# Loads of an eight-core transformer kernel reordered on SyncE's queue, with new instruction orders for four engines

### What is the reference?

```python
def _L0_xattn_ref(queries, keys, values, ...):
    q = (queries @ wq_w + wq_b).reshape(B, S, H, DK).transpose(0, 2, 1, 3)
    k_ext = concatenate([keys @ wk_w + wk_b, mk])
    v_ext = concatenate([values @ wv_w + wv_b, mv])
    ...
    attn = softmax(einsum('bhsd,bhtd->bhst', q, k) / sqrt(DK))
    return einsum('bhst,bhtd->bhsd', attn, v)... @ wo_w + wo_b

def step(carry, xs):                      # layer 1, one token after the other
    r = decay * r + kt * vt
    inp = (qt * r).reshape(B, D) @ Wi.T + bi
    gate = sigmoid(inp @ Wg.T + bg)
    state = tanh((gate * state + (1 - gate) * inp) @ A.T + inp @ Bm.T)
    return (r, state), state @ Wo.T + bo

x = x + tanh(g_xattn[0]) * _L0_xattn_ref(_layernorm(x), ctx_1024, ctx_1024, ...)
x = x + tanh(g_ffn[0]) * _L0_ffn_ref(_layernorm(x), ...)
x = x + tanh(g_xattn[1]) * _L1_xattn_ref(_layernorm(x), ctx_1024, ctx_1024, ...)
x = x + tanh(g_ffn[1]) * _L1_ffn_ref(_layernorm(x), ...)
```

### Which lines change?

The load of `ctx_k` moves from ScalarE to SyncE, behind that of `x`. The loads of `wo` and of the second half of `mv` are issued after three scores instead of one, and those of `signs` and `bo0` after four instead of three. The four lists are new: the same stages in another order, with other counts of `warm` (26 become 19 at the start). In VectorE's list `mask`, which fills both score banks, goes from the front to behind the first layer norm. In ScalarE's list `xt0` goes to the front. Of the lists the beginnings are shown, and of TensorE's the end too.

```diff
 PE_ORDER = """
-warm:0,26 kp:0 kp:1 kp:2 tr0 vp:0 qp:0 kp:3 vp:1 qp:1 sc:0 qp:2 vp:2 sc:1 qp:3 vp:3 sc:2 kp:4 vp:4 tp:0 qp:4 sc:3 ou:0 kp:5 vp:5 tp:1 qp:5 sc:4 ou:1
-tp:2 kp:6 vp:6 qp:6 sc:5 ou:2 sc:6 tp:3 kp:7 vp:7 qp:7 tp:4 ou:3 sc:7 pj:0 tp:5 pj:1 sc:8 ou:4 pj:2 tp:6 pj:3 ou:5 pj:4 tp:7 ou:6 pj:5 ou:7 pj:6 pj:7
...
-st:51 dn:3,0 G:8,0 st:52 dn:4,0 Th:5,0 st:53 G:0,1 lg:1 st:54 U:0,1 st:55 Th:6,0 dn:5,0 st:56 Th:7,0 dn:6,0 st:57 Th:8,0 G:1,1 st:58 U:1,1 st:59 G:2,1
-st:60 dn:7,0 Th:0,1 st:61 U:2,1 st:62 Th:1,1 dn:8,0 st:63 G:3,1 ro:2 U:3,1 G:4,1 dn:0,1 Th:2,1 T2:2 dn:1,1 G:0,2 Th:3,1 lg:2 U:0,2 G:1,2 dn:2,1 U:1,2
-Th:4,1 G:2,2 dn:3,1 U:2,2 dn:4,1 G:3,2 Th:0,2 U:3,2 Th:1,2 warm:1,1 Th:2,2 dn:0,2 G:4,2 dn:1,2 Th:3,2 dn:2,2 Th:4,2 dn:3,2 dn:4,2
+warm:0,19 tr0 kp:0 kp:1 qp:0 kp:2 vp:0 qp:1 sc:0 qp:2 vp:1 kp:3 qp:3 sc:1 sc:2 vp:2 kp:4 tp:0 qp:4 sc:3 ou:0 kp:5 qp:5 tp:1 vp:3 sc:4 ou:1 tp:2 vp:4
+kp:6 qp:6 vp:5 tp:3 sc:5 sc:6 ou:2 vp:6 tp:4 kp:7 qp:7 vp:7 ou:3 sc:7 sc:8 tp:5 ou:4 pj:0 pj:1 tp:6 ou:5 pj:2 tp:7 ou:6 pj:3 pj:4 ou:7 pj:5 pj:6 pj:7
+sc:9 sc:10 T0:0 tp:8 L1:0,0 L1:1,0 L1:2,0 L1:3,0 L2:0,0 L2:1,0 L2:2,0 sc:11 L2:3,0 L2:4,0 L2:5,0 L2:6,0 L2:7,0 tp:9 L3:0,0 L3:1,0 ou:8 sc:12 tp:10
...
+st:56 G:8,0 dn:4,0 st:57 Th:7,0 dn:5,0 st:58 dn:6,0 st:59 G:0,1 U:0,1 G:1,1 Th:8,0 st:60 U:1,1 st:61 G:2,1 U:2,1 Th:0,1 st:62 dn:7,0 Th:1,1 st:63
+dn:8,0 ro:2 G:3,1 U:3,1 dn:0,1 T2:2 Th:2,1 G:4,1 dn:1,1 G:0,2 U:0,2 lg:2 Th:3,1 Th:4,1 G:1,2 U:1,2 dn:2,1 G:2,2 U:2,2 dn:3,1 dn:4,1 G:3,2 U:3,2 Th:0,2
+Th:1,2 G:4,2 dn:0,2 dn:1,2 Th:2,2 Th:3,2 warm:1,1 Th:4,2 dn:2,2 dn:3,2 dn:4,2
 """
 DVE_ORDER = """
-mask ls:0,0 la:0,0 le:0,0 ln:0,0 fsc:0 lm:0,0 xn:0,0 fsc:1 qcols vev:0 vev:1 mx:0 fsc:2 vev:2 rc:0 vev:3 mx:1 pc:0 rc:1 mx:2 vev:4 fsc:3 mx:3 rc:2
...
+ls:0,0 la:0,0 le:0,0 ln:0,0 lm:0,0 xn:0,0 qcols fsc:0 mask vev:0 mx:0 rc:0 vev:1 mx:1 fsc:1 pc:0 rc:1 fsc:2 mx:2 fsc:3 mx:3 vev:2 rc:2 fsc:4 pc:1
...
 """
 ACT_ORDER = """
-kev:0 xt0 kev:1 qev:0 kev:2 qev:1 kev:3 qev:2 ex:0,0 ex:0,1 qev:3 ex:1,0 ex:1,1 qev:4 kev:4 ex:2,0 ex:2,1 ex:3,0 oe:0 kev:5 qev:5 oe:1 ex:3,1 ex:4,0
...
+xt0 kev:0 qev:0 kev:1 kev:2 qev:1 qev:2 ex:0,0 ex:0,1 kev:3 qev:3 ex:1,0 gates ex:1,1 qev:4 kev:4 oe:0 ex:2,0 ex:2,1 kev:5 ex:3,0 qev:5 ex:3,1 ex:4,0
...
 """
 POOL_ORDER = """
-pow0 sta:0 nm:0,0 nm:0,1 nm:1,0 nm:1,1 nm:2,0 nm:2,1 sta:1 nm:3,0 sta:2 nm:3,1 nm:4,0 nm:4,1 fk:0 nm:5,0 nm:5,1 nm:6,0 nm:6,1 bo0:0 nm:7,0 nm:7,1
...
+pow0 nm:0,0 nm:0,1 nm:1,0 nm:1,1 nm:2,0 nm:2,1 nm:3,0 nm:3,1 nm:4,0 nm:4,1 fk:0 nm:5,0 bo0:0 nm:5,1 sta:0 bo0:1 nm:6,0 nm:6,1 nm:7,0 nm:7,1 bo1 fk:1
...
 """

@@ -321,6 +321,7 @@
             @block.sync
             def _(sp):
                 sp.dma_start(x_tok[:].rearrange("p h d -> p (h d)"), a["x"]).then_inc(s_x, 16)
+                sp.dma_start(ctx_k[:], a["ctx_k"]).then_inc(s_ctx_k, 16)
                 sp.dma_start(q_mk[0][:], a["q_mk0"]).then_inc(s_q_mk[0], 16)
                 sp.dma_start(v_w[0][:], a["v0"]).then_inc(s_v_w[0], 16)
                 sp.dma_start(q_mk[1][:], a["q_mk1"]).then_inc(s_q_mk[1], 16)
@@ -330,10 +331,10 @@
                 sp.dma_start(q_mk[2][:], a["q_mk2"]).then_inc(s_q_mk[2], 16)
                 sp.dma_start(v_w[2][:], a["v2"]).then_inc(s_v_w[2], 16)
 
-                sp.wait_ge(s_s, 1)
+                sp.wait_ge(s_s, 3)
                 sp.dma_start(wo[:], a["wo"]).then_inc(s_wo, 16)
                 sp.dma_start(mv[:, MVCUTS[1]], a["mv"][:, MVCUTS[1]]).then_inc(s_mv[1], 16)
-                sp.wait_ge(s_s, 3)
+                sp.wait_ge(s_s, 4)
                 sp.dma_start(signs[:], a["signs"]).then_inc(s_signs, 16)
                 sp.dma_start(bo0[:], a["bo0"].partition_broadcast(P)).then_inc(s_bo0, 16)
                 sp.wait_ge(s_s, 5)
@@ -502,7 +503,6 @@
                         act.wait_ge(s_dn, k - BUF + 1)
                     nc.scalar.copy(h_t[0:rows, k % BUF, 0:w], B_HT[k % 2][0:rows, 0:w]).wait_op(s_ht, k + 1, GE).then_inc(s_hc, 1)
 
-                act.dma_start(ctx_k[:], a["ctx_k"]).then_inc(s_ctx_k, 16)
 
                 nc.scalar.activation(spare[:], minus_half[:], ACT.Tanh).wait_op(s_const, 1, GE)
                 act.wait_ge(s_ctx_k, 16)
```

More of the change, by code:

```diff
@@ L74 @@
 PE_ORDER = """
-warm:0,26 kp:0 kp:1 kp:2 tr0 vp:0 qp:0 kp:3 vp:1 qp:1 sc:0 qp:2 vp:2 sc:1 qp:3 vp:3 sc:2 kp:4 vp:4 tp:0 qp:4 sc:3 ou:0 kp:5 vp:5 tp:1 qp:5 sc:4 ou:1
-tp:2 kp:6 vp:6 qp:6 sc:5 ou:2 sc:6 tp:3 kp:7 vp:7 qp:7 tp:4 ou:3 sc:7 pj:0 tp:5 pj:1 sc:8 ou:4 pj:2 tp:6 pj:3 ou:5 pj:4 tp:7 ou:6 pj:5 ou:7 pj:6 pj:7
-sc:9 sc:10 T0:0 tp:8 L1:0,0 L1:1,0 L1:2,0 L2:0,0 L1:3,0 L2:1,0 L2:2,0 tp:9 L2:3,0 L2:4,0 L2:5,0 L2:6,0 L3:0,0 L2:7,0 sc:11 L3:1,0 sc:12 ou:8 tp:10
-sc:13 ou:9 T1:0 sc:14 Wi:0 tp:11 Bm:0 Wg:0 ou:10 pj:8 Zd:0 tp:12 pj:9 st:1 ou:11 st:2 sc:15 st:3 tp:13 pj:10 st:4 ou:12 st:5 tp:14 pj:11 st:6 ou:13
@@ L79 @@
[L79 to L82, removed]
@@ L83 @@
-st:36 U:0,0 warm:1,1 st:37 G:1,0 warm:1,1 st:38 U:1,0 warm:1,1 st:39 warm:1,1 G:2,0 st:40 U:2,0 warm:1,1 st:41 warm:1,1 G:3,0 st:42 Th:0,0 U:3,0 st:43
-Th:1,0 G:4,0 st:44 U:4,0 dn:0,0 st:45 G:5,0 Th:2,0 st:46 U:5,0 Th:3,0 st:47 G:6,0 Th:4,0 st:48 U:6,0 ro:1 st:49 G:7,0 dn:1,0 st:50 U:7,0 dn:2,0 T2:1
-st:51 dn:3,0 G:8,0 st:52 dn:4,0 Th:5,0 st:53 G:0,1 lg:1 st:54 U:0,1 st:55 Th:6,0 dn:5,0 st:56 Th:7,0 dn:6,0 st:57 Th:8,0 G:1,1 st:58 U:1,1 st:59 G:2,1
-st:60 dn:7,0 Th:0,1 st:61 U:2,1 st:62 Th:1,1 dn:8,0 st:63 G:3,1 ro:2 U:3,1 G:4,1 dn:0,1 Th:2,1 T2:2 dn:1,1 G:0,2 Th:3,1 lg:2 U:0,2 G:1,2 dn:2,1 U:1,2
@@ new lines @@
+ou:9 sc:13 T1:0 sc:14 Wi:0 tp:11 Bm:0 Wg:0 ou:10 tp:12 Zd:0 sc:15 st:1 ou:11 st:2 pj:8 pj:9 st:3 tp:13 pj:10 st:4 ou:12 st:5 tp:14 pj:11 st:6 ou:13
+st:7 tp:15 st:8 ou:14 st:9 pj:12 pj:13 st:10 ou:15 st:11 pj:14 pj:15 st:12 warm:1,4 st:13 warm:1,4 st:14 T0:1 warm:1,3 st:15 L1:0,1 L1:1,1 L1:2,1
+st:16 L1:3,1 L2:0,1 st:17 L2:1,1 st:18 L2:2,1 L2:3,1 st:19 L2:4,1 st:20 L2:5,1 L2:6,1 st:21 L2:7,1 L3:0,1 st:22 L3:1,1 st:23 warm:1,5 st:24 warm:1,4
+st:25 warm:1,5 st:26 warm:1,2 T1:1 warm:1,1 st:27 warm:1,1 Wi:1 warm:1,1 st:28 warm:1,1 Bm:1 warm:1,1 st:29 Wg:1 warm:1,3 st:30 warm:1,2 Zd:1 st:31
@@ new lines @@
+warm:1,3 ro:0 st:32 warm:1,5 st:33 warm:1,4 st:34 T2:0 warm:1,2 st:35 lg:0 G:0,0 st:36 U:0,0 warm:1,1 st:37 G:1,0 warm:1,1 st:38 U:1,0 warm:1,1 st:39
+G:2,0 st:40 U:2,0 warm:1,1 st:41 G:3,0 st:42 U:3,0 warm:1,1 st:43 G:4,0 st:44 Th:0,0 U:4,0 st:45 Th:1,0 G:5,0 st:46 Th:2,0 U:5,0 st:47 dn:0,0 Th:3,0
+st:48 ro:1 st:49 G:6,0 Th:4,0 st:50 U:6,0 warm:1,1 st:51 dn:1,0 warm:1,1 st:52 G:7,0 Th:5,0 st:53 U:7,0 T2:1 st:54 Th:6,0 dn:2,0 st:55 dn:3,0 lg:1
+st:56 G:8,0 dn:4,0 st:57 Th:7,0 dn:5,0 st:58 dn:6,0 st:59 G:0,1 U:0,1 G:1,1 Th:8,0 st:60 U:1,1 st:61 G:2,1 U:2,1 Th:0,1 st:62 dn:7,0 Th:1,1 st:63
@@ L88 @@
+dn:8,0 ro:2 G:3,1 U:3,1 dn:0,1 T2:2 Th:2,1 G:4,1 dn:1,1 G:0,2 U:0,2 lg:2 Th:3,1 Th:4,1 G:1,2 U:1,2 dn:2,1 G:2,2 U:2,2 dn:3,1 dn:4,1 G:3,2 U:3,2 Th:0,2
+Th:1,2 G:4,2 dn:0,2 dn:1,2 Th:2,2 Th:3,2 warm:1,1 Th:4,2 dn:2,2 dn:3,2 dn:4,2
 """
 DVE_ORDER = """
-mask ls:0,0 la:0,0 le:0,0 ln:0,0 fsc:0 lm:0,0 xn:0,0 fsc:1 qcols vev:0 vev:1 mx:0 fsc:2 vev:2 rc:0 vev:3 mx:1 pc:0 rc:1 mx:2 vev:4 fsc:3 mx:3 rc:2
-pc:1 mx:4 vev:5 rc:3 pc:2 rc:4 fsc:4 mx:5 vev:6 pc:3 rc:5 vev:7 mx:6 pc:4 mx:7 rc:6 fsd:0 pc:5 fsd:1 fsd:2 rc:7 mx:8 halfa:0 pc:6 rc:8 pc:7 res0:0
@@ L92 @@
[L92 to L99, removed]
@@ L100 @@
-up:2,1 res3:0 uq:2,1 res2:2 ls:3,2 rt:9,1 la:3,2 xc:3,2 up:3,1 le:3,2 uq:3,1 xf:2 rs:2,1 ln:3,2 rt:10,1 rt:11,1 up:4,1 lm:3,2 rs:0,2 rt:12,1 rs:1,2
-uq:4,1 rt:0,2 rs:2,2 rt:1,2 rt:2,2 rt:3,2 up:0,2 rt:4,2 uq:0,2 rt:5,2 rt:6,2 rt:7,2 up:1,2 rt:8,2 uq:1,2 rt:9,2 up:2,2 uq:2,2 rt:10,2 rt:11,2 res3:1
-up:3,2 uq:3,2 up:4,2 uq:4,2 rt:12,2 res3:2
+ls:0,0 la:0,0 le:0,0 ln:0,0 lm:0,0 xn:0,0 qcols fsc:0 mask vev:0 mx:0 rc:0 vev:1 mx:1 fsc:1 pc:0 rc:1 fsc:2 mx:2 fsc:3 mx:3 vev:2 rc:2 fsc:4 pc:1
+vev:3 mx:4 rc:3 fsd:0 fsd:1 pc:2 vev:4 vev:5 rc:4 pc:3 mx:5 fsd:2 mx:6 vev:6 rc:5 pc:4 vev:7 rc:6 mx:7 pc:5 rc:7 mx:8 pc:6 pc:7 rc:8 res0:0 ls:1,0
@@ new lines @@
+la:1,0 xc:1,0 mx:9 pc:8 mx:10 rc:9 le:1,0 ln:1,0 lm:1,0 fsx:0 rc:10 mx:11 scan pc:9 halfa:1 res1:0 halfa:0 ls:2,0 la:2,0 le:2,0 mx:12 ln:2,0 rc:11
+lm:2,0 xn:2,0 pc:10 ret:0 rc:12 mx:13 pc:11 dr:0 mx:14 rc:13 gd:0 pc:12 gd:1 mx:15 gd:2 rc:14 gd:3 pc:13 gd:4 gd:5 rc:15 pc:14 gd:6 gd:7 gd:8 pc:15
+gd:9 gd:10 gd:11 res0:1 gd:12 ls:1,1 la:1,1 gd:13 xc:1,1 gd:14 le:1,1 gd:15 ln:1,1 lm:1,1 gd:16 gd:17 gd:18 gd:19 gd:20 gd:21 gd:22 fsx:1 res1:1 gd:23
+ls:2,1 la:2,1 le:2,1 gd:24 ln:2,1 gd:25 lm:2,1 xn:2,1 gd:26 ret:1 gd:27 gd:28 gd:29 dr:1 gd:30 gd:31 res2:0 gd:32 ls:3,0 la:3,0 gd:33 le:3,0 xc:3,0
@@ new lines @@
+gd:34 xf:0 ln:3,0 lm:3,0 gd:35 rs:0,0 rs:1,0 gd:36 rt:0,0 rt:1,0 gd:37 rt:2,0 rt:3,0 up:0,0 gd:38 uq:0,0 rt:4,0 gd:39 rt:5,0 up:1,0 gd:40 uq:1,0
+rt:6,0 gd:41 rt:7,0 up:2,0 rt:8,0 gd:42 uq:2,0 gd:43 up:3,0 gd:44 uq:3,0 gd:45 gd:46 up:4,0 uq:4,0 gd:47 gd:48 res2:1 gd:49 ls:3,1 up:5,0 la:3,1 gd:50
+rt:9,0 uq:5,0 gd:51 le:3,1 rt:10,0 xc:3,1 up:6,0 gd:52 uq:6,0 ln:3,1 rt:11,0 gd:53 gd:54 lm:3,1 rs:2,0 xf:1 up:7,0 rs:0,1 gd:55 rt:12,0 uq:7,0 gd:56
```

(22 more changed lines are left out.)

### What does the profiler show before the change?

One profiled execution on the slowest core, in us unless ns is written; L12 is line 12 of the kernel. 1 busy time (PEld: TensorE's weight loads), 2 busy tenths in 40 slices (PEclk: granted clock), 3 DMA queues, 4 the chain that ended last, 5 costly groups with the idle time before them and its releaser, 6 DMA issues.

```text
span 133.6 us, 4068 instructions; the slowest of 8 cores (130.0 to 133.6 us)
## 1 busy us (share of the span) xinstructions
PE 124.0 (93%) x1458; PEld 101.4 (76%) x1458; DVE 74.4 (56%) x308; ACT 61.2 (46%) x224; POOL 41.9 (31%) x74
## 2 busy tenths in 40 slices
PE   4999959999998899999999999999999999999992
PEld 4977848787876887798879987888788976755560
DVE  3344570577928339856342235276666866598752
ACT  4025680889864337656234222323364454434340
POOL 2200335094994433576001001020441501150510
PEclk9999996899999999999999999999999999999999
DMA  2999970131713506920000000001000000000000
GB/s 76 273 234 271 273 203 19 37 88 37 201 39 71 170 0 116 255 110 2 5 0 2 0 5 2 0 0 43 1 0 0 0 5 0 2 20 5 0 10 12
DMA packets 5043, 8.64 MB, mean 65 GB/s; under 512 B 736, under 2 KB 1824, under 8 KB 5024
## 3 DMA queue, kind: packets, MB, share of 16 engines
q1 hardware_dynamic: 4880, 7.98, 22.3%
q10 hardware_dynamic: 144, 0.41, 0.9%
HBM read 8.12 MB, written 0.13 MB: 62 GB/s over the span
## 4 chain that ended last, share of the span: by engine, by line
PE 79%; DVE 8%; issue 6%; ACT 3%; POOLq 1%; POOL 0%; DVEq 0%; ACTq 0%
PE bank L946 9%; PE bank L783 9%; PE bank L913 6%; PE score L971 6%; PE bank L848 6%; PE bank L864 5%; PE score L836 5%; PE bank L1037 4%; PE score L974 4%; PE bank L879 3%; PE bank L807 3%; PE bank L816 3%; PE bank L797 3%; PE bank L869 3%; PE score L1010 2%
## 5 line engine op out<-in xcount | busy, mean ns | idle before, releaser
L369 POOL TENSOR_TENSOR prob<-prob,inv_sum 128x256 f32<-128x256 f32 x32 | 19.1, 615 | 25.1 <-DVE inv_sum L584 24.9
L483 ACT ACTIVATE state<-bank 128x4 f32<-128x4 f32 x64 | 11.1, 173 | 29.3 <-PE bank L946 28.8
L946 PEld LDWEIGHTS bank<-gated,half_a 128*128 128x128 f32 x126 | 18.8, 189 | 6.0 <-DVE gated L681 4.5
L681 DVE SCALAR_TENSOR_TENSOR gated<-bank,state 128x4 f32<-128x4 f32 x63 | 10.1, 160 | 21.7 <-ACT state L483 20.9
L946 PE MATMUL bank<-gated,half_a 128*128 128x4 f32 x126 | 21.5, 241 | 0.1
L783 PE MATMUL bank<-ident 128*128 128x128 f32 x92 | 18.6, 320 | 1.8 <-POOL ident L421 1.8
L446 ACT ACTIVATE prob<-score,row_min 128x256 f32<-128x256 f32 x32 | 14.9, 471 | 7.6 <-PE bank L848 4.7
L415 POOL TENSOR_TENSOR hid<-gu,chosen 128x256 f32<-128x256 f32 x16 | 9.8, 615 | 25.3 <-DVE chosen L724 15.5
L364 POOL TENSOR_TENSOR rstd<-mean_var,minus_half 128x1 f32<-128x1 f32 (+1 forms) x8 | 4.6, 573 | 35.5 <-DVE mean_var L547 35.5
L783 PEld LDWEIGHTS bank<-ident 128*128 128x128 f32 x92 | 14.3, 179 | 1.9 <-issue 1.8
L589 DVE COPY pt<-bank 128x512 f32<-128x512 f32 x16 | 11.0, 688 | 5.9 <-PE bank L848 5.3
(11 more groups left out here) (136 smaller groups left out, 225.3 us busy)
## 6 DMA issues: line engine op xcount, KB each, us to landing
expert<-in_gate_w SPq DMA_DIRECT2D x4, 256.0 KB, 3.7
expert<-in_up_w SPq DMA_DIRECT2D x4, 256.0 KB, 4.5
expert<-in_down_w SPq DMA_DIRECT2D x4, 256.0 KB, 4.2
...
```

Of the source, the lines that this page charges most:

```text
L369: nc.gpsimd.tensor_tensor(pb, pb, inv_sum[:, i % 2, e:e + 1].to_broadcast([P, KW]), ALU.mult).wait_op(s_inv, i + 1, GE).then_inc(s_pn, 1)
L483: nc.scalar.activation(of_step(state[:, h, :], t), of_step(B_Z[h][:, 0:TH], t), ACT.Tanh).wait_op(s_z, t + 1, GE).then_inc(s_st, 1)
L946: nc.tensor.matmul(of_step(B_Z[t // SH][:, 0:TH], t), half_a[:, 0, :], gated[:, (t - 1) % 2, :], start=False, stop=True, skip_group_check= ...
```

### What were the times without the change?

| | before |
|---|---|
| time, median of 3 (lowest to highest) | 134.0 us (133.49 to 134.29) |
| time of the profiled execution | 135.11 us |
| its span, slowest core (core 1) | 133.6 us |
| spans of cores 0 to 7 | 130.2, 133.6, 130.9, 132.1, 130.0, 131.7, 131.7, 130.8 us |
| busy in core 1: TensorE / VectorE / ScalarE / GpSimd | 93% / 56% / 46% / 31% |
| chain that ended last | PE 79%, DVE 8%, issue 6%, ACT 3% |

### Did it help?

Slower: a run takes 4.5% more time than it did.

| | after |
|---|---|
| time, median of 10 (lowest to highest) | 139.84 us (139.41 to 141.04) |
| kernel before beside it, median of 10 | 134.47 us |
| ratio after to before | 1.0449, 95% interval 1.0395 to 1.0503 |
| time of the profiled execution | 140.11 us |
| its span, slowest core (core 5) | 138.6 us |

What follows compares the result with a forecast made beforehand. The prediction took TensorE to bound the kernel, with the slowest core setting the time. From 134.0 us it took 1.0 for earlier x and 0.3 for dropped transposes, and added 0.2 for the new order: about 132.9 us, range 131.3 to 134.6.

Steps and rivals of the forecast that it cites:

- TensorE bounds the kernel: Whole kernel: after the start TensorE hardly idles, so a microsecond it loses early is carried to the end.
- the slowest core sets the time: Whole kernel: profiled spans differ by 3.6 us between cores of equal work, through load landing times and TensorE stalls.
- `x` would land earlier and alike on all cores: Start: with the context behind it, x lands nearer 2.7 us than 3.6, giving late cores about 1.0 us.
- The orders behind the start: Steps and experts: same work in a new order, one expert product more after the last step, 0.2 us lost.
- holding some loads back is worth nothing: Later transfers: holding loads back moves their traffic rather than removing it; nothing was counted.
- took the clock for granted: TensorE: a lower clock was considered only with waiting, as on core 1 (0.64 for 4 us, some 1.4 us more).
- Its strongest way to the other side: Start: late x idles TensorE 3.7 us after 19 warm transposes; 1.2 us more, clock another 1.4; slower had chance 0.23.

### Why was the prediction wrong?

The prediction was 132.9 us, 1.1 us less than before; the kernel took 139.84 us. The main cause of the measured outcome is a fall of TensorE's granted clock from 1.00 to 0.81 (about 1.95 GHz) between 11 and 12 us, on at least four of the eight cores in every execution, which lasts to the end of the kernel. With the same instructions and zeros in three projection weights the clock stayed full and the kernel took 129.66 us; with the true weights it took 139.84 us, 10.2 us more. Against the 134.47 us before, the change is thus a gain of some 4.8 us in its orders and loads, and a loss of some 10.2 us by the clock. The 129.66 us are of another attention, but of the same instruction stream, and the cores agree: with zeros they spanned 125.1 to 130.0 us, and the cores of the changed kernel that kept the full clock with the true weights 125.2 to 131.4 us.

The Trainium skill, "TensorE: Matmul & The Clock Gate", section "Seeing it yourself", describes a peak-current limiter that takes TensorE to 13/16 of its clock once three cores of a die run dense matmuls, and that depends on the data. The traces agree on the level (0.81) and on the data (none of the five executions with zeros fell). They differ on its reach: it is said to take the whole die, and here cores 0 and 1 ran at 1.00 with cores 2 and 3 at 0.83 in one execution. That a current limit is at work is the page's reading; the runs here show the level, that it lasts, and that it depends on the operands.

Point by point:

- That TensorE bounds the kernel, and that the slowest core sets the time, was right, and it is why a clock that is 19% lower on four to eight cores decides the time.
- That `x` would land earlier and alike on all cores was right, and more than counted: VectorE began on it at 3.4 to 3.8 us on all cores, against 4.8 to 6.7 us before. The load took 2.2 to 2.6 us, less than the 2.7 us it was compared with. But this was booked as 1.0 us at the end, and with the load order alone the kernel took 134.63 us, no gain (ratio 0.9994, 0.9948 to 1.0041). TensorE lost it again between 14 and 20 us; in one core it had waited 1.5 us for value weights just before. At full clock some 1.0 us may be left of it in the whole change, an estimate: 130.68 us with the new orders behind the start alone, 129.66 us with everything new and zeros in the weights.
- The orders behind the start were booked as 0.2 us lost, by counting the work left after the last step. This term was wrong in sign and size: with the new orders behind the start alone the kernel took 130.68 us, a ratio of 0.976. In one core the recurrence passed in 56.97 us from its first step to its last instead of 58.98, and what follows the last step took 16.5 us instead of 17.4, although one expert product more lies there. The prediction had counted the products left after the steps, and not looked at how the other work is placed between them. This miss alone would have made the forecast too high; it is not why the kernel became slower.
- That holding some loads back is worth nothing was not tested by itself: no kernel had that edit alone, and none had the new start and the early `x` without it.
- The step that failed above all, and put the time outside the forecast: the prediction took the clock for granted as long as TensorE stays busy, and saw danger only in idle time. Its strongest way to the other side, 136.6 us by a long idle time after the 19 warm transposes, was another mechanism. That one exists: with the new lists and the context still on ScalarE's queue one core idled 4.3 us and ran at 0.50 until nearly 16 us, yet that kernel took 132.75 us. In the changed kernel the idle time was below 1 us, and with 26 warm transposes instead of 19 it took 140.24 us just the same.

Which part of the change makes the fall certain was taken apart as far as this: the lists without the load order, 132.75 us, never fell so; the load order without the lists, 134.63 us, never; the loads and late lists of the changed kernel with the start of before fell in one of four executions; with the new start it was 12 of 12, and 6 of 6 with 26 warm transposes. So it takes the new start together with the new loads. That the early `x` is what counts of the loads is likely and not shown, for no kernel had the new start and the early `x` without the loads held back. Those were asked for at 13.5 to 14.6 us, behind the fall at 11.4 to 11.9 us. In the kernel before the first of them was asked for 0.7 us after the first scores began, so holding them back can have changed at most the last 1.7 us before the fall (an estimate from these times).

Why this start makes the fall certain is open. All times count from a core's own first instruction, so the cores can be compared with each other only roughly. Nearness in time alone does not explain it: the first scores began within 0.9 us on the eight cores of the changed kernel (9.5 to 10.3 us), but within 1.2 us both with 26 warm transposes, which fell, and with the load order alone, which did not. The density of one core alone does not either. From 8 to 10 us every core that fell was busy for 2.00 of 2 us, and the cores with the load order alone for 1.66 to 1.95 us; but with 26 warm transposes one core was busy for 2.00 us as well and kept its clock, beside a neighbour at 1.58 us, and with zeros all eight were at 2.00 us and kept it. That with the true weights both cores of a pair must be dense at once fits these traces; it is a guess.
